# Attention in a decoder layer: units of four heads instead of pairs, and the causal mask moved from TensorE to VectorE

**Profiler page.** The page is one execution under the profiler, slowest core; times in us unless marked ns, Lnnn a source line. Parts: engine busy times, 40 slices in busy tenths (PEclk is TensorE's granted clock), DMA queues, the critical chain, the costliest instruction groups (busy, mean ns, idle before and its releaser), DMA issues.

```text
span 785.3 us, 13865 instructions
## 1 busy us (share of the span) xinstructions
PE 695.3 (89%) x4418; PEld 493.6 (63%) x4418; DVE 548.8 (70%) x944; ACT 401.5 (51%) x1075; POOL 379.3 (48%) x325
## 2 busy tenths in 40 slices
PE   1998999999999983879999999999679997999981
PEld 0676767676676761657777777777568883555430
DVE  4666586776758645688989889998758454555275
ACT  5878777787777781311222222222536760666433
POOL 0000303031230315759999999999324552454433
PEclk9999999999999996889999999999899999999996
DMA  9899999999990004026531323324029213444283
GB/s 343 346 287 276 267 152 142 141 141 143 141 139 20 1 1 117 4 61 125 119 105 60 120 60 71 109 61 135 7 42 215 67 68 95 141 137 128 98 265 134
DMA packets 64293, 99.81 MB, mean 127 GB/s; under 512 B 3776, under 2 KB 36544, under 8 KB 63744
## 3 DMA queue, kind: packets, MB, share of 16 engines
q1 hardware_dynamic: 45440, 64.85, 36.8%
q0 software_dynamic: 18816, 34.50, 17.1%
HBM read 91.94 MB, written 50.45 MB: 181 GB/s over the span
## 4 chain that ended last, share of the span: by engine, by line
PE 65%; DVE 16%; ACT 6%; issue 4%; DMA 3%; POOL 2%; SPq 2%; DVEq 0%; POOLq 0%; ACTq 0%
PE ps L1838 22%; PE ps L2028 5%; PE ps L1909 4%; PE ps L1653 4%; PE ps L1667 4%; PE ps L1680 4%; PE ps L1842 3%; PE ps L1621 3%; PE ps L2049 2%; DVE small L1029 2%; ACT probs L763 2%; PE ps L1882 2%; PE ps L2072 2%; PE ps L1657 2%; PE ps L1709 2%
## 5 line engine op out<-in xcount | busy, mean ns | idle before, releaser
L1838 PE MATMUL ps<-kvh,toep 128*128 128x512 f32 x558 | 181.9, 407 | 5.3 <-DVE kvl L1291 5.3
L878 ACT ACTIVATE kvh<-kv 128x1024 fp32r<-128x1024 f32 x64 | 54.2, 847 | 174.4 <-POOL kv L587 174.4
L1838 PEld LDWEIGHTS ps<-kvh,toep 128*128 128x128 f32 x558 | 104.7, 190 | 43.1 <-DVE kvl L1291 10.4
L587 POOL TENSOR_TENSOR kv<-x1T,ctxT 128x1024 f32 (+1 forms) x64 | 124.9, 1969 | 8.2 <-PE ps L1842 5.6
L1838 PE MATMUL ps<-kvl,toep 128*128 128x512 f32 x279 | 110.1, 394 | 0.0
L1125 DVE TENSOR_REDUCE small<-ps 128x2 f32<-128x256 f32 (+1 forms) x128 | 65.3, 552 | 59.1 <-PE ps L1657 59.1
L763 ACT ACTIVATE probs<-ps,small 128x128 f32<-128x128 f32 (+1 forms) x256 | 104.8, 441 | 2.6 <-DVE small L1132 1.4
L527 POOL TENSOR_TENSOR small<-small 128x2 f32<-128x2 f32 x7 | 4.9, 702 | 195.9 <-DVE small L1173 195.9
L1299 DVE TENSOR_TENSOR prod<-ps,ctxT 128x2048 f32<-128x2048 f32 x32 | 73.3, 2291 | 19.8 <-PE ps L1842 19.8
L771 ACT ACTIVATE probsT<-ps 128x384 f32<-128x384 f32 x128 | 56.0, 493 | 41.0 <-PE ps L1667 40.4
L1309 DVE TENSOR_REDUCE red<-prod 128x256 f32<-128x2048 f32 x32 | 73.2, 2286 | 2.3
(11 more groups left out here) (212 smaller groups left out, 1305.9 us busy)
## 6 DMA issues: line engine op xcount, KB each, us to landing
slot_dram<-kpad SPq DMA_DIRECT2D x1, 17476.0 KB, 147.2
toep_dram<-k_dram SPq DMA_DIRECT2D x1, 16384.0 KB, 69.4
toep<-toep_dram POOLq DMA_DIRECT2D x16, 1024.0 KB, 5.8
w<-w_t POOLq DMA_DIRECT2D x3, 2048.0 KB, 15.0
slot_x<-slot_dram SPq DMA_DIRECT2D x39, 128.5 KB, 2.1
ctxT<-ctx_t SPq DMA_DIRECT2D x1, 4096.0 KB, 29.8
yg<-y_dram SPq DMA_DIRECT2D x16, 256.0 KB, 3.0
out<-orow SPq DMA_DIRECT2D x16, 256.0 KB, 2.0
```

What stands on the lines that cost most here:

```text
L587: nc.gpsimd.tensor_tensor(kv[:, s, mc:mc + 2, :].rearrange("p c (b j i) -> p (c b) j i", b=B, i=FI), over_i(filter_cols(x1T, h)[:, rows, : ...
L1838: last = nc.tensor.matmul(bank(s * C + lc), toep[:, q, hh % 2, part, block_], moving[:, s, mc, :], start=mc == 0 and n == 0, stop=mc == lc ...
```

**Starting point.**

- time, median of 3 runs (lowest to highest): 786.66 us (785.39 to 787.97)
- the profiled execution: its own time, its span: 786.89 us, 785.3 us
- busy share of the span: TensorE, VectorE, ScalarE, GpSimd: 89%, 70%, 51%, 48%
- chain that ended last: TensorE, VectorE, ScalarE: 65%, 16%, 6%
- granted TensorE clock, mean: 0.956 of full speed

**Task.**

```python
qkv = _bitlinear(x, w_qkv).reshape(B, N, 3, H, D)      # 16 heads of 32; rounded activations and weights
q, k, v = (qkv[:, :, 0], qkv[:, :, 1], qkv[:, :, 2])
attn = jnp.einsum('bnhd,bmhd->bhnm', q, k) * SCALE
causal = jnp.tril(jnp.ones((N, N), dtype=bool))
attn = jnp.where(causal, attn, NEG)                     # NEG = -9e15
attn = jax.nn.softmax(attn, axis=-1)
out = jnp.einsum('bhnm,bmhd->bnhd', attn, v).reshape(B, N, C)
return _bitlinear(out, w_proj)
...
x = _layernorm(x + _L0_attn_ref(x, L0_attn_w_qkv, L0_attn_w_proj), axis=-1)
```

**Modification.**

- A unit is four heads. Their scores go to four row tiles, t = 1 for all four heads and then t = 0, and their products with v to four column tiles. Scores run one unit ahead, in the same four banks.
- The matmul with the mask goes. VectorE does one `tensor_tensor_reduce` for each head and row tile: it adds the mask to the scores in PSUM, writes their negative to the probabilities' buffer in SBUF, and keeps the minimum. ScalarE takes exp from SBUF, in place, with scale -1.
- The other pieces of work stand at new places within a batch on all engines, and the rounding of x is done a batch further ahead; a copy of the scales (`vinv`) serves v. Batch 1 is taken out of the loops.
- The copy of the normalised rows to x1 is a DMA issued by GpSimd instead of an instruction of ScalarE (but for the last batch).

```diff
-TAIL = {0: [("aT", 0), ("aT", 1)], 2: [("oqT", 0), ("oqT", 1)], 3: [("proj", 0)], 4: [("proj", 1)], 6: [("x1T", 0), ("x1T", 1)]}
-OWN = {1: [("qk", 3)]}
-FRONT = {3: [("xqT", 0), ("rs", 0)], 4: [("qk", 0)], 5: [("qk", 1)], 6: [("qk", 2)],
-         7: [("v", 0), ("v", 1)]}
+TAIL = {0: [("aT", 0), ("aT", 1)], 1: [("oqT", 0), ("oqT", 1)], 2: [("proj", 0), ("proj", 1)]}
+LAST = [("x1T", 0), ("x1T", 1)]
+OWN = {0: [("qk", 3)]}
+FRONT = {0: [("xqT", 0), ("rs", 0)], 1: [("qk", 0)], 2: [("qk", 1)], 3: [("qk", 2), ("v", 0), ("v", 1)]}
...
+            def x1_store(j):
+
+                pool.wait_ge(xn_ready, j + 1)
+                pool.dma_start(x1[:, ds(j * TB, TB), :], xn[:, :, :]).then_inc(x1_stored, 16)
...
-            def exps(b, p):
+            def exps(b, q):
...
                         last = nc.scalar.activation(
-                            probs[:, p % 4 // 2, k, lo:hi], ps[:, k, lo:hi], ACT.Exp, bias=negmax[:, o:o + 1],
-                            accum_out=rowsum[:, t * HEADS + head:t * HEADS + head + 1])
-                last.then_inc(probs_ready, 1)
+                            probs[:, q % 2, k, lo:hi], probs[:, q % 2, k, lo:hi], ACT.Exp, scale=-1.0,
+                            bias=negmax[:, o:o + 1], accum_out=rowsum[:, t * HEADS + head:t * HEADS + head + 1])
+                    if k % 2 == 1:
+                        last.then_inc(probs_ready, 1)
...
-            def maxima(b, p):
-
-                k0, k1 = pair_heads(p)
-                dve.wait_ge(scores_ready, b * PAIRS + p + 1)
-                for t in range(TB):
-                    lo, hi = (0, P) if t == 0 else (P, 3 * P)
-                    nc.vector.reduce_max(negmax.rearrange("p (u g t) -> p u g t", g=2, t=TB)[:, p % 4, :, t],
-                                         ps[:, k0:k1, lo:hi], axis=AX.X, negate=True).then_inc(negmax_ready, 1)
+            def maxima(b, q):
+
+                dve.wait_ge(scores_ready, b * STEPS + q + 1)
+                if not isinstance(b, int) or b * STEPS + q > 1:
+
+                    dve.wait_ge(pT_ready, (b * STEPS + q - 1) * G)
+                dve.sem_inc(dve_waited, 1)
+                for k in range(G):
+                    for t in range(TB):
+                        lo, hi = (0, P) if t == 0 else (P, 3 * P)
+                        o = (q % 2 * G + k) * TB + t
+                        nc.vector.tensor_tensor_reduce(
+                            probs[:, q % 2, k, lo:hi], ps[:, k, lo:hi],
+                            maskb[:, 1 - t:2, :].rearrange("p x n -> p (x n)"), -1.0, NO_MINIMUM, ALU.add, ALU.min,
+                            negmax[:, o:o + 1]).then_inc(negmax_ready, 1)
...
-            def score(b, p, w):
+            def score(b, q, w, before=None):
...
-                    for g in range(k0, k1):
+                    for g in range(G):
                         rows = slice(g * DH, (g + 1) * DH)
-                        nc.tensor.matmul(ps[:, g, lo:hi], qkT[rows, hg, 0, t * P:(t + 1) * P],
-                                         qkT[rows, hg, 1, 0:(t + 1) * P], start=t == 1, stop=False)
-
-                for g in range(k0, k1):
-                    last = nc.tensor.matmul(ps[:, g, 0:4 * P].rearrange("p (x n) -> p x n", x=2)[:, :, 0:P],
-                                            identb[:, :], maskb[:, :].unsqueeze(1).to_broadcast([P, 2, P]),
-                                            start=False, stop=True)
+                        last = nc.tensor.matmul(ps[:, g, lo:hi], qkT[rows, hg, 0, t * P:(t + 1) * P],
+                                                qkT[rows, hg, 1, 0:(t + 1) * P], start=True, stop=True)
...
-            def weigh(p, w):
-
-                hs, hg = (2 * p, 2 * p + 1), p // 2
-                for h in hs:
+            def weigh(q, w):
+
+                hs = [G * q + k for k in range(G)]
+                for h in hs[1:]:
                     pe.wait_ge(w_free[w.side("pT", h)], w.after("pT", h))
                 for k in range(3):
                     for h in hs:
...
```

More of the change, by code:

```diff
@@ L19 @@
 MASKED = -9.0e15
+NO_MINIMUM = 3.0e38
 FH, FI = 32, 8
@@ L97, in wait @@
         self.engine.wait_ge(self.sem, self.k)
+STEPS = HEADS // G
 def work_order(tail, front):
     names = []
-    for p in range(PAIRS):
-        names += [("pT", 2 * p), ("pT", 2 * p + 1)]
-        names += OWN.get(p, []) + front.get(p, []) + tail.get(p, [])
-    return names
-TAIL = {0: [("aT", 0), ("aT", 1)], 2: [("oqT", 0), ("oqT", 1)], 3: [("proj", 0)], 4: [("proj", 1)], 6: [("x1T", 0), ("x1T", 1)]}
-OWN = {1: [("qk", 3)]}
-FRONT = {3: [("xqT", 0), ("rs", 0)], 4: [("qk", 0)], 5: [("qk", 1)], 6: [("qk", 2)],
-         7: [("v", 0), ("v", 1)]}
-PROLOGUE = [n for p in sorted(FRONT) for n in FRONT[p]]
+    for q in range(STEPS):
+        names += [("pT", G * q + k) for k in range(G)]
+        names += OWN.get(q, []) + tail.get(q, []) + front.get(q, [])
+    return names
+TAIL = {0: [("aT", 0), ("aT", 1)], 1: [("oqT", 0), ("oqT", 1)], 2: [("proj", 0), ("proj", 1)]}
+LAST = [("x1T", 0), ("x1T", 1)]
+OWN = {0: [("qk", 3)]}
+FRONT = {0: [("xqT", 0), ("rs", 0)], 1: [("qk", 0)], 2: [("qk", 1)], 3: [("qk", 2), ("v", 0), ("v", 1)]}
+PROLOGUE = [("xqT", 0), ("rs", 0), ("qk", 0), ("qk", 1), ("qk", 2), ("v", 0), ("v", 1)]
 EPILOGUE = [("aT", 0), ("aT", 1), ("oqT", 0), ("proj", 0), ("oqT", 1), ("proj", 1), ("x1T", 0), ("x1T", 1)]
@@ L309, in decoder_layer @@
             "ostep", "oq_ready", "oqT_ready", "proj_ready"))
-        lstep, var_ready, rstd_ready, xn_ready, x1T_ready, x1_stored = (sem(n) for n in (
-            "lstep", "var_ready", "rstd_ready", "xn_ready", "x1T_ready", "x1_stored"))
+        lstep, var_ready, rstd_ready, xn_ready, x1T_ready, x1_stored, x1_last_stored = (sem(n) for n in (
+            "lstep", "var_ready", "rstd_ready", "xn_ready", "x1T_ready", "x1_stored", "x1_last_stored"))
         diag_made = sem("diag_made")
@@ L379, in decoder_layer @@
         WORK, OUT = (4, 5, 7), 6
-        first_order = work_order({}, {**FRONT, 5: [("sum", 1)] + FRONT[5]})
-        order, last_order = work_order(TAIL, FRONT), work_order(TAIL, {})
+        first_order = work_order({}, {**FRONT, 2: FRONT[2] + [("sum", 1)]})
+        order, last_order = work_order(TAIL, FRONT) + LAST, work_order(TAIL, {}) + LAST
         def then(start, names, times=1):
@@ L521, in _ @@
             nc.gpsimd.tensor_copy(identb[:, :], ident[:, :]).then_inc(consts_ready, 1)
-            nc.gpsimd.tensor_copy(maskb[:, :], mask[:, :]).then_inc(consts_ready, 1)
+            nc.gpsimd.memset(maskb[:, 0, :], 0.0).then_inc(consts_ready, 1)
+            nc.gpsimd.tensor_copy(maskb[:, 1, :], mask[:, :]).then_inc(consts_ready, 1)
             def root1(j):
@@ L748, in round_weights @@
                     nc.scalar.activation(wproj[:, :, :], pstage[:, :, :], ACT.Copy, bias=-MAGIC).then_inc(wq_ready, 1)
-            def exps(b, p):
-                k0, k1 = pair_heads(p)
-                act.wait_ge(negmax_ready, b * (2 * PAIRS) + 2 * p + 2)
-                if p == PAIRS:
+            def exps(b, q):
+                if q == STEPS:
                     act.wait_ge(rowsum_used, b + 1)
-                for k in range(k0, k1):
-                    head = p % PAIRS * 2 + k - k0
+                for k in range(G):
+                    if k % 2 == 0:
+                        act.wait_ge(negmax_ready, (b * STEPS + q) * TB * G + (k + 2) * TB)
+                    head = q % STEPS * G + k
                     for t in range(TB):
                         lo, hi = (0, P) if t == 0 else (P, 3 * P)
-                        o = p % 4 * 4 + (k - k0) * 2 + t
+                        o = (q % 2 * G + k) * TB + t
                         last = nc.scalar.activation(
-                            probs[:, p % 4 // 2, k, lo:hi], ps[:, k, lo:hi], ACT.Exp, bias=negmax[:, o:o + 1],
-                            accum_out=rowsum[:, t * HEADS + head:t * HEADS + head + 1])
-                last.then_inc(probs_ready, 1)
+                            probs[:, q % 2, k, lo:hi], probs[:, q % 2, k, lo:hi], ACT.Exp, scale=-1.0,
+                            bias=negmax[:, o:o + 1], accum_out=rowsum[:, t * HEADS + head:t * HEADS + head + 1])
+                    if k % 2 == 1:
+                        last.then_inc(probs_ready, 1)
             def pT_copy(b, w, h):
@@ L797, in values @@
                     nc.scalar.activation(vS[:, t, :], bank(WORK[side]), ACT.Copy,
-                                         scale=xinv[:, t:t + 1]).then_inc(w_free[side], 1)
+                                         scale=inv[:, t:t + 1]).then_inc(w_free[side], 1)
             def attnT_copy(b, half_):
@@ L819, in x1T_copy @@
                                      ACT.Copy).then_inc(w_free[side], 1)
-            def x1_store(j):
-                act.wait_ge(xn_ready, j + 1)
-                nc.scalar.activation(x1[:, ds(j * TB, TB), :], xn[:, :, :], ACT.Copy).then_inc(x1_stored, 1)
             def batch(b, first, final):
                 w = work_banks(b, first, final)
-                for p in range(PAIRS):
```

(182 more changed lines are left out.)

50 lines of the change are left out of this document (24 added, 26 removed).

**After the run.** Faster: a run takes 3.3% less time than it did.

The changed kernel takes 761.68 us (median of 4 runs, 757.28 to 762.30) beside 787.32 us before (4 runs on the same chip): a ratio of 0.9666, 95% interval 0.9625 to 0.9707, 25.6 us less. The profiled execution took 762.3 us, its span 760.7.

What follows compares the result with a forecast made beforehand. The prediction took TensorE to bound the attention, 34.2 us per batch; with 29 to 30 us expected, eight batches at some 4.6 us less give 37 us, the rest unchanged: 750 us, range 732 to 778.

Steps and rivals of the forecast that it cites:

- The main cause: Attention: TensorE, busy 33.6 of 35 us, sets the pace; without mask groups and with four-head units it needs 25 to 29.
- two thirds of the overlap: TensorE, scores and products with v: four heads at a pair's cost would save 6.5 us per batch; two thirds counted on.
- VectorE's total: Attention, per batch: a pair's two reductions, 1.10 us, become four masked ones, 1.3 us; VectorE needs some 26 us.
- The strongest counter case for a slower kernel: Masked reductions drain accumulators, 0.23 us each: 7.4 us more on VectorE, batch 36 us, kernel 801 us; slower 0.10.
- The waits: Attention: three engines at 25 to 29 us and single-buffered scores make waits show; 29 to 30 us per batch.
- Eight equal batches: Whole attention: eight batches at some 4.6 us less each give 37 us; the rest of the kernel stays.
- Removing the mask from TensorE: Attention, per batch: eight mask groups of 0.33 us leave TensorE, 2.6 us, for certain.

**Why the prediction was right, and where it was off.**

The forecast was 750 us, 732 to 778, faster with a chance of 0.86. The kernel took 761.7 us beside 787.3: 25.6 us less where 37 were expected.

**The main cause, and it was right.** The forecast took TensorE as the engine that sets the pace, and that four heads on four tiles would cost it little more than two. They did: scores and products with v of four heads cost TensorE what those of two had cost, 0.86 us against 0.85 and 0.79 against 0.78, and eight mask groups of 0.33 us per batch went. The forecast counted on two thirds of the overlap; it came nearly whole, and TensorE's busy time per batch fell from 32.9 to 25.6 us (24.3 in a batch at full clock). With scores and products issued pair after pair, and one column on the whole array put between the two pairs of scores, each pair took 0.86 us again and the kernel 773.8 us; without the column it took 757.5. So some 16 us hang on the scores of four heads standing together alone (of which the column itself, 0.10 us in 32 units, is 3). What counts for the scores is that nothing on the whole array stands between them; the order of the heads hardly does (0.95 us in pairs, 0.94 mixed). The products took 1.10 us in pairs and 0.86 mixed. The Trainium skill's page "TensorEngine Tiling (Array Packing)", section Key Properties, says that tiles can load and multiply in parallel and that changing the tiling mode drains the engine; the trace agrees with both, with 0.86 us for two heads or four, and 1.81 for two groups around one column.

**VectorE's total was sized well, in part by luck.** Some 26 us per batch were expected and 26.0 measured, after 24.1. But the forecast had 1.6 us for the masked reductions (eight pairs with two more starts each, at an estimated 0.1 us that no row before showed), and they grew by (73.3 - 65.3) / 8 = 1.0. Another 0.8 us is a small operation that waits for GpSimd (0.94 us in place of 0.17, last section), which the forecast did not have. The strongest counter case for a slower kernel, an accumulator read of 0.23 us in each masked reduction, did not come: the eight of a unit took 2.2 us, with reads of 0.08 us.

**The waits were too small in the sum.** 29 to 30 us per batch were expected, 30.6 came. TensorE's idle time per batch rose from 34.2 - 32.9 = 1.3 us to 30.6 - 25.6 = 5.0. Another term was missing: a lower clock, for about 0.5 us per batch (last section). The timeline of TensorE in the changed kernel:

```profile
160.92 0.62 PE L1633 MATMUL ps<-identb,xq 128*128 128x128 bf16 x8
...
165.39 0.86 PE L1711 MATMUL ps<-probsT,vS 128*32 128x128 f32 x24 [0.69 <-ACT probsT L776]
167.31 0.62 PE L1731 MATMUL ps<-identb,oq 128*128 128x128 bf16 x8 [1.06 <-DVE oq L1050]
```

and half a batch earlier, in the same view:

```profile
145.19 0.94 PE L1689 MATMUL ps<-qkT 32*128 32x256 f32 x16 [0.97 <-DVE small L1144]
146.06 1.00 PE L1698 MATMUL ps<-ident,probs 128*128 128x128 f32 x6
149.14 1.24 PE L1698 MATMUL ps<-ident,probs 128*128 128x128 f32 x6 [2.08 <-DVE qkT L1129]
150.18 1.92 PE L1655 MATMUL ps<-xqT,wqkv 128*128 128x256 bf16 x8
```

Four waits, 0.69 + 1.06 + 0.97 + 2.08 = 4.8 us, three of them for VectorE, which worked without a pause from 138.2 to 154.9 us. That VectorE's work lies in the loop was shown by taking half the columns of its masked reductions away: 3.1 us less per batch on VectorE made the batch 2.2 us shorter and the kernel 751.5 us (1.7 us shorter beside a batch at the same clock). Moving one VectorE operation of 1.2 us into a pause of VectorE made batches 0.9 to 1.5 us shorter (the kernel's 757.7 us overlaps the change's by its interval). Moving the copy that ends the 2.08 us wait ahead of other work, with VectorE's total as it was, left three steady batches at 91.7 us instead of 91.8, and the kernel came out 6.1 us slower by losses in its first and last batches: the longest wait on a list was not the one to cut.

**Eight equal batches was the wrong step of the sum.** The forecast took eight batches at 4.6 us less each, 37 us. Batches 1 to 7 together gained 29.7 us, 4.2 each on the mean and 3.6 in the middle ones. But batch 0 lost 2.9 us and the stretch from the last products to the convolution 3.0, so 37 became 24 at the start of the convolution. In batch 0 little fills the waits, and the granted clock is a mean of 0.81 where it was 1.00 before (TensorE, timeline):

```profile
24.38 0.94 PE L1689 MATMUL ps<-qkT 32*128 32x256 f32 x16
...
28.50 1.04 PE L1665 MATMUL ps<-wqkv,xqT 128*128 128x512 bf16 x4 [2.22 <-DVE qkT L1129]
31.58 1.67 PE L1689 MATMUL ps<-qkT 32*128 32x256 f32 x16 [2.04 <-ACT vS L803]
```

The next unit's scores come 7.2 us after the first's, because VectorE does all eight reductions before it frees a bank, and ScalarE all exps before it copies v; before, the second scores followed 1.2 us after the first. Those later scores take 1.67 us instead of 0.94, at the lower clock. At the other end, the transposes of batch 6's normalised rows now stand behind batch 7's last products, and those of its attention rows start 2.8 us behind these products, where it was 0.7. These two losses are read from the traces; no run took them away alone.

**Removing the mask from TensorE was worth little by itself.** With the mask products put back the kernel took 766.9 us, 5.3 us more, and a steady batch 30.7 us instead of 30.6: the work taken out (put back as four products in 0.45 us, 1.8 us per batch) had turned into waiting time and a slower clock there. In the profiled executions most of the difference came in the first batches: 4.2 of the 5.4 us by which the convolution started later.

**Not taken apart.** The new places of the other pieces of work, the copy of x1 by DMA and the products with v in runs of four were not put back alone. What each of them holds of the 25.6 us, no run shows.

**What to carry to other kernels.**

Small products on row or column tiles should be issued in one run that uses all the tiles, with nothing on the whole array inside it (shown here for the row tiles: 16 us of the kernel). The order within the run made hardly any difference to the row tiles and 0.24 us a unit to the column tiles. When such a change takes a quarter off the engine that sets the pace, look for the next loop before counting the gain: here three engines at 26 us each, with one set of buffers for the scores between them, made 30.6 (that a second set would help, no run shows). When one wait is taken away, compare steady batches, since first and last batches and the parts that were not touched can move the total the other way. And price the first and the last round of a pipeline apart from the steady ones, since longer units made filling and draining longer here, by 2.9 and 3.0 us.

**What the runs showed of the hardware.**

A small VectorE operation can wait for a GpSimd instruction. In the changed kernel's timeline, VectorE's operation on two columns takes 0.94 us in place of 0.17 when it starts while GpSimd's product of the skip term runs, and ends with it; VectorE first, GpSimd below (140.23 + 1.97 = 142.20, and 141.27 + 0.94 = 142.21):

```profile
140.03 1.21 DVE L1032 TENSOR_REDUCE small<-x 128x2 f32 x1
141.27 0.94 DVE L1034 TENSOR_SCALAR small<-small 128x2 f32<-128x2 f32 x1
142.25 0.17 DVE L1036 RECIPROCAL small<-small 128x2 f32<-128x2 f32 x1
```

```profile
140.23 1.97 POOL L543 TENSOR_TENSOR convT<-ctxT,small 128x1024 f32 x1 [8.86 <-DVE small L1211]
```

With the skip sum moved, GpSimd's product ran from 137.61 to 139.59, and it was the copy of two columns that waited, to 139.61, instead of taking 0.16 us:

```profile
138.50 1.11 DVE L1058 COPY small<-small 128x2 f32<-128x2 f32 x1
```

```profile
137.61 1.98 POOL L543 TENSOR_TENSOR convT<-ctxT,small 128x1024 f32 x1 [6.55 <-DVE small L1211]
```

The reduction that ran beside the product took its 1.21 us. The Trainium skill's page "SBUF — State Buffer", section "SBUF: two separate sides", says that VectorE's two-port modes and GpSimd take a shared port pair in turn, for a whole instruction; the trace agrees, with 0.94 and 1.11 us. In which mode these two operations ran, no row shows.

The granted clock fell behind waits of TensorE, but not behind every one. In the changed kernel, most batches ran at a mean of 0.94: after the waits of 0.97 and 2.08 us, eight products took 1.92 us instead of 1.05, about what 1.2 GHz makes of 2.4. The stretches show the fall and the return (last columns: granted clock, DMA share, GB/s):

```profile
149.20:153.00 3.80, 3.80 (x38) 2.89 (x38) 3.80 (x21) 3.07 (x13) 0.04 (x1) 0.55 1.13 141
153.20:157.00 3.80, 3.80 (x38) 2.59 (x35) 1.67 (x5) 3.65 (x11) 0.36 (x1) 1.00 1.11 151
```

A batch that kept 1.00 throughout took 30.1 us (100.25 to 130.32 between the same transposes) where the others took 30.6, so by these two kinds of batch the clock cost about 0.5 us per batch; with the skip sum moved they differ as much, 29.1 and 29.7. The batch at 1.00 had the same two waits, of 0.98 and 2.08 us (before 115.17 and 119.12): the waits alone do not decide, and what does is open.
